# Norm statistics combined on GpSimd in place of VectorE, and GpSimd's large fills placed behind VectorE's first parts

## The diff under test

The variance and mean of a norm are no longer made by `bn_aggr` on VectorE. `bn_stats` leaves mean and sum of squared deviations of the even and the odd channels apart; GpSimd now combines these itself: difference of the two means (`apart`), its square, a quarter of it (`between`); sums of means and of squares (`both`), from which the negated mean and the variance within plus epsilon (`within`); and `between` plus `within`. That makes nine instructions in `deviations` in place of four. `statistics` on VectorE now waits until GpSimd has used the statistics of the sequence before. The last sequence's two norms, in the tail, keep their aggregations.

In the head GpSimd waits for the second low part (`low[1]`) ahead of the fills of `vals[0]`, `k_st[1]` and `vals[1]`; TensorE turns x ahead of the bias, and VectorE copies its half of `xT` ahead of the bias's columns. All five tables of steps are new. The diff, whole but for the declarations of the five new tiles and semaphores of each norm:

```diff
--- before.py
+++ after.py
@@ -82,11 +82,11 @@
 ROW_DMAS = P // 32
 
 
-PE_AT = {'xT': 2, 'q': 5, 'k': 8, 'v': 13, 'proj': 16, 'x1T': 29, 'kT': 33, 'r': 36, 'kv': 39}
-ACT_AT = {'xT': 3, 'q': 5, 'q_full': 5, 'k': 8, 'k_full': 10, 'q_mid': 10, 'v': 13, 'k_mid': 14, 'norm2': 7, 'norm2b': 19, 'norm1': 22, 'norm1b': 23, 'share0': 29, 'share1': 29, 'share2': 30, 'share3': 30, 'kT': 33, 'r': 36}
-DVE_AT = {'aggregates2': 2, 'rows1': 7, 'rden1': 8, 'ynT': 13, 'add1': 16, 'stats1': 18, 'stats1b': 17, 'aggregates1': 18, 'rows0': 28, 'rden0': 35, 'gated': 39, 'stats2': 1}
-POOL_AT = {'deviations2': 4, 'q_rest': 4, 'k_rest': 11, 'q_low': 11, 'yn1': 9, 'k_low': 15, 'residual': 36, 'deviations1': 17, 'mix1': 27, 'mix0': 31, 'yn0': 39, 'squares': 34, 'add2': 37}
-SP_AT = {'q_high': 2, 'k_high': 2, 'q_mid': 2, 'q_low': 7, 'k_mid': 13, 'k_low': 13, 'store': 18, 'x_res': 25, 'x_in': 33}
+PE_AT = {'xT': 1, 'q': 5, 'k': 9, 'v': 13, 'proj': 16, 'x1T': 29, 'kT': 33, 'r': 36, 'kv': 39}
+ACT_AT = {'xT': 1, 'q': 5, 'q_full': 5, 'k': 10, 'k_full': 10, 'q_mid': 9, 'v': 13, 'k_mid': 15, 'norm2': 7, 'norm2b': 17, 'norm1': 23, 'norm1b': 26, 'share0': 29, 'share1': 29, 'share2': 30, 'share3': 30, 'kT': 33, 'r': 36}
+DVE_AT = {'rows1': 7, 'rden1': 8, 'ynT': 13, 'add1': 16, 'stats1': 17, 'stats1b': 17, 'rows0': 28, 'rden0': 32, 'gated': 39, 'stats2': 1}
+POOL_AT = {'deviations2': 2, 'q_rest': 5, 'k_rest': 12, 'q_low': 14, 'yn1': 7, 'k_low': 14, 'residual': 34, 'deviations1': 18, 'mix1': 30, 'mix0': 32, 'yn0': 39, 'squares': 33, 'add2': 37}
+SP_AT = {'q_high': 2, 'k_high': 8, 'q_mid': 4, 'q_low': 18, 'k_mid': 18, 'k_low': 19, 'store': 33, 'x_res': 27, 'x_in': 19}
 MX_BANKS, EX_BANKS = 3, 3
 
 
@@ -212,6 +212,11 @@
         mv = [sb(f"mv{i}", [P, NT, 2]) for i in range(2)]
         var_eps = [sb(f"var_eps{i}", [P, NT]) for i in range(2)]
         rstd = [sb(f"rstd{i}", [P, NT]) for i in range(2)]
+        apart = [sb(f"apart{i}", [P, NT]) for i in range(2)]
...
         neg_mean = [sb(f"neg_mean{i}", [P, NT]) for i in range(2)]
         shift = [sb(f"shift{i}", [P, NT]) for i in range(2)]
 
@@ -265,6 +270,11 @@
         xres_ready = sem("xres_ready")
         bn = [sem("bn1"), sem("bn2")]
         mean_var = [sem("mean_var1"), sem("mean_var2")]
+        apart_ready = [sem("apart_ready1"), sem("apart_ready2")]
...
         var_ready = [sem("var_ready1"), sem("var_ready2")]
         rstd_ready = [sem("rstd_ready1"), sem("rstd_ready2")]
         neg_mean_ready = [sem("neg_mean_ready1"), sem("neg_mean_ready2")]
@@ -549,15 +559,15 @@
             pe.wait_ge(idle_ready, 1)
             turn_idle(7)
             pe.wait_ge(ident_ready, 2)
+            pe.wait_ge(xin_loaded[0], 16)
+            for half in range(2):
+                for t in half_tiles(half):
+                    last = pe.transpose((sh_ps, ex_ps[0])[half][:, t * P:(t + 1) * P], x_in[0][:, t, :], ident[:, :])
+                last.then_inc(x_turned[half], 1)
             pe.wait_ge(b_rows_ready, 10)
             for i in range(4):
                 last = pe.transpose(pv_ps[:, i:i + 1], b_turn[:, i, :], ident[0:1, 0:1])
             last.then_inc(b_turned, 1)
-            pe.wait_ge(xin_loaded[0], 16)
-            for half in range(2):
-                for t in half_tiles(half):
-                    last = pe.transpose((sh_ps, ex_ps[0])[half][:, t * P:(t + 1) * P], x_in[0][:, t, :], ident[:, :])
-                last.then_inc(x_turned[half], 1)
             pe.wait_ge(xT_first, 2)
             for i, w in enumerate(w_first):
                 pe.wait_ge(w_first_ready, 3 * i + 3)
@@ -881,15 +891,9 @@
 
             def statistics(i, b, src, tiles):
 
+                wait(dve, var_ready[i], b)
                 for t in tiles:
                     dve.bn_stats(stats[i][:, t, :], src[:, t, :]).then_inc(bn[i], 1)
-
-            def aggregates(i, b):
-
-                wait(dve, rstd_ready[i], b)
-                wait(dve, bn[i], b * NT + NT)
-                for t in range(NT):
-                    dve.bn_aggr(mv[i][:, t, :], stats[i][:, t, :]).then_inc(mean_var[i], 1)
 
             def attention_added(step_b, b):
                 wait(dve, xres_ready, b + 1)
@@ -955,10 +959,10 @@
             dve.wait_ge(w_in_loaded, 16)
             for i in range(2):
                 first_order(w_first[i][:, :], w_in[:, i * C:(i + 1) * C], w_first_ready)
+            dve.wait_ge(x_turned[1], 1)
+            dve.tensor_copy(xT[:, HALF:T], ex_ps[0][:, HALF:T]).then_inc(xT_first, 1)
             dve.wait_ge(b_turned, 1)
             dve.tensor_copy(b_cols[:, :], pv_ps[:, 0:4]).then_inc(b_cols_ready, 1)
-            dve.wait_ge(x_turned[1], 1)
-            dve.tensor_copy(xT[:, HALF:T], ex_ps[0][:, HALF:T]).then_inc(xT_first, 1)
             first_rests(0)
             first_rests(1)
             first_lows(0)
@@ -990,8 +994,6 @@
                     denominators(b, 0)
                 if b >= 2 and at == DVE_AT["stats2"]:
                     ffn_statistics(b - 2)
-                if b >= 2 and at == DVE_AT["aggregates2"]:
-                    aggregates(1, b - 2)
                 if has_prev(b):
                     if at == DVE_AT["rows1"]:
                         rows_back(b - 1, 1)
@@ -1005,15 +1007,12 @@
                         attention_statistics(b, b - 1, (0, 1))
                     if at == DVE_AT["stats1b"]:
                         attention_statistics(b, b - 1, (2, 3))
-                    if at == DVE_AT["aggregates1"]:
-                        aggregates(0, b - 1)
                     if at == DVE_AT["gated"]:
                         ffn_gated(b, b - 1)
 
 
             last_b = NB - 1
             ffn_statistics(last_b - 1)
-            aggregates(1, last_b - 1)
             dve.wait_ge(pv_done, GROUPS)
             dve.wait_ge(yn_done, 2 * NB - 1)
             for half in range(2):
@@ -1147,10 +1146,21 @@
 
             def deviations(i, b):
 
-                wait(pool, mean_var[i], b * NT + NT)
+                even, odd = stats[i][:, :, 1:3], stats[i][:, :, 4:6]
+                wait(pool, bn[i], b * NT + NT)
                 wait(pool, (x1_done, o_done)[i], b * NT)
-                pool.tensor_scalar(var_eps[i][:, :], mv[i][:, :, 1], EPS, None, ALU.add).then_inc(var_ready[i], 1)
-                pool.tensor_scalar(neg_mean[i][:, :], mv[i][:, :, 0], -1.0, None, ALU.mult).then_inc(neg_mean_ready[i], 1)
+                pool.tensor_tensor(apart[i][:, :], stats[i][:, :, 1], stats[i][:, :, 4], ALU.subtract).then_inc(apart_ready[i], 1)
+                pool.tensor_tensor(both[i][:, :, :], even, odd, ALU.add).then_inc(both_ready[i], 1)
+                wait(pool, apart_ready[i], b + 1)
+                pool.tensor_tensor(apart_sq[i][:, :], apart[i][:, :], apart[i][:, :], ALU.mult).then_inc(apart_sq_ready[i], 1)
+                wait(pool, both_ready[i], b + 1)
+                pool.tensor_scalar(neg_mean[i][:, :], both[i][:, :, 0], -0.5, None, ALU.mult).then_inc(neg_mean_ready[i], 1)
+                pool.tensor_scalar(within[i][:, :], both[i][:, :, 1], 1.0 / C, EPS, ALU.mult, ALU.add).then_inc(within_ready[i], 1)
+                wait(pool, apart_sq_ready[i], b + 1)
+                pool.tensor_scalar(between[i][:, :], apart_sq[i][:, :], 0.25, None, ALU.mult).then_inc(between_ready[i], 1)
+                wait(pool, between_ready[i], b + 1)
+                wait(pool, within_ready[i], b + 1)
+                pool.tensor_tensor(var_eps[i][:, :], between[i][:, :], within[i][:, :], ALU.add).then_inc(var_ready[i], 1)
                 wait(pool, var_ready[i], b + 1)
                 pool.tensor_tensor(rstd[i][:, :], var_eps[i][:, :], exponent[:, :], ALU.pow).then_inc(rstd_ready[i], 1)
                 wait(pool, neg_mean_ready[i], b + 1)
@@ -1201,6 +1211,7 @@
             pool.wait_ge(mask_ready, 1)
             pool.affine_select(out=mask_wide[:, T - P:T], in_=mask_wide[:, T - P:T], compare_op=ALU.is_ge,
                                fill=MASKED, base=0, pattern=[[-1, P]], channel_multiplier=1).then_inc(mask_ready, 1)
+            pool.wait_ge(low[1], 1)
             values_prepared(0)
             pool.memset(k_st[1][:, :, :].bitcast(U32), 0).then_inc(k_zeroed, 1)
             values_prepared(1)
@@ -1254,7 +1265,7 @@
                 for half in range(2):
                     tiles = half_tiles(half)
                     here = slice(tiles.start, tiles.stop)
-                    pool.wait_ge(mean_var[i], last_b * NT + tiles.stop)
+                    pool.wait_ge(mean_var[i], tiles.stop)
                     pool.tensor_scalar(var_eps[i][:, here], mv[i][:, here, 1], EPS, None, ALU.add
                                        ).then_inc(var_ready[i], 1)
                     pool.wait_ge(var_ready[i], last_b + half + 1)
```

More of the change, by code:

```diff
@@ L214, in block_kernel @@
         rstd = [sb(f"rstd{i}", [P, NT]) for i in range(2)]
+        apart = [sb(f"apart{i}", [P, NT]) for i in range(2)]
+        apart_sq = [sb(f"apart_sq{i}", [P, NT]) for i in range(2)]
+        both = [sb(f"both{i}", [P, NT, 2]) for i in range(2)]
```

(15 more changed lines are left out.)

## What the kernel has to compute

```python
q, k, v = split(x @ w_attn + b_attn)                 # 16 heads of 8 channels
y  = softmax(causal(q @ k.T / sqrt(8))) @ v
x1 = layernorm(x + y @ w_proj + b_proj)              # first norm
xp = x1 moved by one position
r  = sigmoid((mu_r * x1 + (1 - mu_r) * xp) @ W_r.T)
k2 = square(relu((mu_k * x1 + (1 - mu_k) * xp) @ W_k.T))
out = layernorm(x1 + r * (k2 @ W_v.T))               # second norm
layernorm(x) = (x - mean(x)) / sqrt(var(x) + 1e-5)   # over the 128 channels
```

## Baseline

| | |
|---|---|
| median of 3 runs | 330.85 us (329.65 to 331.15) |
| the profiled execution's own time | 329.82 us |
| its span, from the first to the last instruction | 328.0 us |
| mean granted TensorE clock | 0.962 |

### Profiler output for the unedited kernel

How to read it: one execution, slowest core, us unless ns; L and a number is a source line. 1 busy time by engine, 2 the same in 40 slices (tenths; PEclk the granted TensorE clock), 3 DMA queues, 4 the chain that set the end, 5 groups by cost and what they waited for, 6 DMA issues and landing times.

```text
span 328.0 us, 7818 instructions
## 1 busy us (share of the span) xinstructions
PE 284.1 (87%) x2450; PEld 117.7 (36%) x2450; DVE 286.8 (87%) x1292; ACT 251.8 (77%) x504; POOL 211.8 (65%) x356
## 2 busy tenths in 40 slices
PE   3848887999899979997999889988999798969872
PEld 1502332334344424442353335342534243312441
DVE  7579888999999999999999999999899899961375
ACT  1202797779897989798979898998889896689440
POOL 8300284648587857887688758874987488455832
PEclk9975799999999999999999999999999999997997
DMA  2072051214110521144113411243104310011011
GB/s 84 8 168 70 7 142 52 64 47 121 53 47 8 151 81 35 34 119 116 34 36 99 134 33 35 58 125 87 33 24 129 83 36 1 3 35 33 2 32 32
DMA packets 32939, 20.43 MB, mean 62 GB/s; under 512 B 7297, under 2 KB 32898, under 8 KB 32898
## 3 DMA queue, kind: packets, MB, share of 16 engines
q1 hardware_dynamic: 31394, 19.08, 21.8%
q10 hardware_dynamic: 1504, 0.85, 1.1%
HBM read 4.72 MB, written 2.10 MB: 21 GB/s over the span
## 4 chain that ended last, share of the span: by engine, by line
DVE 40%; POOL 27%; issue 16%; PE 6%; ACT 5%; SPq 3%; DMA 2%; POOLq 0%; DVEq 0%; ACTq 0%
DVE masked L851 25%; POOL probs L1104 10%; POOL mixT L1169 5%; POOL x_res L1145 2%; POOL rstd L1155 2%; POOL kact L1173 2%; DVE stats L885 2%; ACT probs L675 2%; ACT x L719 2%; DVE mv L892 2%; DVE y_rows L869 2%; DVE h L898 1%; DVE ynT L880 1%; SPq L317 1%; DVE m_max L851 1%
## 5 line engine op out<-in xcount | busy, mean ns | idle before, releaser
L851 DVE CUSTOM_DVE_ANT_0 masked<-mx_ps,mask_wide 128x384 f32<-128x384 f32 (+3 forms) x512 | 217.5, 481 | 8.3 <-PE mx_ps L485 7.8
L675 ACT ACTIVATE probs<-ex_ps 128x512 f32<-128x512 f32 x320 | 172.9, 607 | 29.7 <-PE ex_ps L500 29.3
L485 PE MATMUL mx_ps<-k_st,q_st 64*128 64x384 bf16 (+3 forms) x512 | 108.7, 312 | 13.9 <-DMA k_st<-k_part 6.9
L500 PE MATMUL ex_ps<-q_st,k_st 64*128 64x128 bf16 (+3 forms) x512 | 103.0, 304 | 10.7 <-DMA q_st<-m_turn 6.1
L1104 POOL TENSOR_SCALAR_AFFINE_SELECT probs<-probs 128x512 f32<-128x512 f32 x128 | 80.1, 639 | 34.7 <-ACT probs L675 34.1
L516 PE MATMUL pv_ps<-probs,vals 128*32 128x512 f32 (+3 forms) x1024 | 95.6, 447 | 3.1 <-DVE y_rows L869 2.1
L500 PEld LDWEIGHTS ex_ps<-q_st,k_st 64*128 64x128 bf16 x512 | 33.0, 94 | 96.1 <-ACT probs L675 66.0
L485 PEld LDWEIGHTS mx_ps<-k_st,q_st 64*128 64x128 bf16 x512 | 34.1, 95 | 34.3 <-DVE m_max L851 16.9
L851 DVE DVE_READ_ACCUMULATOR2_ANT m_max<- 128x1 f32 x512 | 42.3, 83 | 0.0
L516 PEld LDWEIGHTS pv_ps<-probs,vals 128*32 128x32 f32 x1024 | 20.6, 108 | 32.9 <-issue 23.9
L1112 POOL CAST m_part<-m_max 128x16 bf16<-128x16 f32 x32 | 6.3, 198 | 30.6 <-DVE m_max L851 30.6
(11 more groups left out here) (143 smaller groups left out, 347.2 us busy)
## 6 DMA issues: line engine op xcount, KB each, us to landing
q_st<-q_part SPq DMA_DIRECT2D x42, 128.0 KB
k_st<-k_part SPq DMA_DIRECT2D x42, 128.0 KB, 2.4
x_in<-in_L_attn_x_dram SPq DMA_DIRECT2D x8, 256.0 KB, 2.9
q_st<-m_turn SPq DMA_DIRECT2D x128, 2.0 KB
x_res<-in_L_attn_x_dram SPq DMA_DIRECT2D x8, 256.0 KB, 2.8
out_dram<-o_sb SPq DMA_DIRECT2D x7, 256.0 KB, 2.6
q_st<-q_part SPq DMA_DIRECT2D x4, 96.0 KB
k_st<-k_part SPq DMA_DIRECT2D x4, 96.0 KB, 3.1
```

The costliest lines, as they stand in the source:

```text
L485: last = mm(ps[:, at:at + n], q_st[b % 2][side, slot, t * P:(t + 1) * P], k_st[b % 2][side, slot, 0:n], start=True, stop=True)
L500: last = mm(ps[:, at:at + n], k_st[b % 2][side, slot, t * P:(t + 1) * P], q_st[b % 2][side, slot, t * P:T], start=True, stop=True)
L675: act.activation(dst, src, ACT.Exp, scale=SCALE).then_inc(exp_done, 1)
L851: last = dve.tensor_tensor_reduce(out=masked[unit % len(masked)][:, at:at + n], in0=mx_ps[unit % MX_BANKS][:, at:at + n], in1=mask_wide[:, ...
```

## Expected

The prediction took VectorE to bound the full sequences, with GpSimd handing over too late twice in each. From 329.82 us, -3.8 (head) and -1.3 (sequences) gave 324.7, and 325.7 against the median; range 322 to 329.5.

## Timing with the edit

The kernel now needs 1.5% less time.

| | before | changed | ratio (95% interval) |
|---|---|---|---|
| median of 4 runs | 330.89 us | 326.06 us (324.93 to 326.69) | 0.985 (0.982 to 0.988) |
| profiled execution (span) | 329.82 (328.0) | 326.69 (324.9) | |

The changed kernel is 4.8 us faster. The forecast was 325.7 us, range 322 to 329.5, faster with a chance of 0.79: the time came as forecast, 0.4 us beside it. Its two terms did not come at the sizes given, and the two errors nearly cancel; that it came so close is in part luck.

What follows compares the result with a forecast made beforehand.

Steps and rivals of the forecast that it cites:

- Its two terms: The forecast's two savings: 3.8 us in the head and 1.3 us over 6.5 sequences.
- The head, -3.8 forecast: Head: fills moved behind VectorE's first copies, first product near 7.4 us in place of 11.19; ends 3.3 and 4.7 us.
- Eight aggregations off VectorE, 0.65 us a sequence: Sequences: VectorE works 0.65 us less in each, at most 4 us in 6.5 sequences.
- What is late next is VectorE itself: Turn at 197.27: GpSimd's split comes 0.6 us earlier, the 0.47 wait goes, and VectorE is next late.
- Five more instructions per norm, 1.25 us: GpSimd's norms: 0.95 to 1.6 us more each, 1.25 taken; hand-over 0.3 later behind the first norm, about 0 behind the second.
- -0.2 per sequence, -1.3 in all: Sequences: +0.3 at one hand-over, -0.47 at another, over 6.5 sequences; bounds -7.3 and +4.2 us.
- The queues, 0 with bounds of 0.7: SyncE's reordered DMAs of q, k and maxima: from -0.7 to +0.7 us, taken as 0.
- The tail, 0: Tail: fewer aggregations ahead save nothing, and GpSimd's added 1.25 us lies in its 2.00 us of idle time: 0.
- The head doesn't move: Rival: head copies are slow for another reason than the fills, or their wait is replaced; 329.5 us, chance 0.13.
- All realised: Rival: all of VectorE's freed time is gained in the sequences as hand-overs keep up; about 321 us, chance 0.17.
- The new place of the fills holds the reductions: Rival in the head: a fill delays VectorE's first reductions, 1.9 us back; 327.6 us, within the forecast's chance of 0.55.
- GpSimd becomes the bound: Rival: added GpSimd instructions make hand-overs behind both norms late, 1.1 us a sequence; 334 us, chance 0.08.

Runs made afterwards that it cites:

- the second profile of the changed kernel: The changed kernel itself, unaltered, run again on the same chip as other runs: 325.45 us, 0.984.
- the order alone: Kernel before, with only x turned ahead of the bias and copied first, the fills where they were: 330.84 us against 330.78.
- the head alone: Kernel before with only the new head (fills later, x turned first), run twice: 327.08 us against 331.94, 0.984; 325.60 against 330.82, 0.986.
- All but the head: Changed kernel with the old fills and old order of the turns; new norm and step tables kept: 329.79 us against 331.94, 0.996.
- the experiment: Changed kernel with four small GpSimd instructions per norm in place of nine, the odd channels' statistics left out: 323.52 us, 0.976.
- the old tables: Changed kernel (new head, new norm) with the step tables of before: 333.77 us, 1.007.

## Review

### Why the prediction was right, point by point

- **The head, -3.8 forecast.** Right in its mechanism, too small by 0.6 us: the first product at 6.75 where 7.4 was given, because the weight copies end at 6.36 (given: 6.5 to 7.0), with x long turned, and the copy of x behind them at 6.70 (given: 7.4 at the latest). Its lower end, 3.3, is out; its upper end, 4.7, named the product at 1.98 us, and that is what the second profile of the changed kernel has (5.46 to the first exponentials). The fills start at 13.49 (given: 14.1) and hold nothing, as taken. The Trainium skill, SBUF — State Buffer, section Who interferes with whom, which the prediction weighed here, lets a copy in a two-port mode be blocked for a whole GpSimd instruction, and an operation with at most one SBUF input outside these modes not. The rows agree on both sides: copies between two SBUF tiles last as long as the fill (1.91 beside 1.80), reductions with one PSUM and one SBUF input don't (0.69). No run here shows which mode the copies ran in. Not seen: part of the gain can be given back at once. S0 is 0.4 to 1.4 us longer than before in most profiles with the new head. The granted clock goes with it. From windows of 1 us the clock is back at 1.00 at about 34.4 us in the changed kernel and at 37.2 in before, 5.3 and 3.7 us after the first exponentials. Over the fourteen profiles S0 is 10.9 to 11.2 us where this lag is 3.7 to 4.2, 11.4 to 12.2 at 4.8 to 7.7, and 12.1 to 12.5 at 8.1 to 8.9. The longest, 12.53, is the order alone, with the fills where they were; so it is the clock that S0 follows, not the head as such. The clock was not changed by itself. As a whole the head gives more than 3.8: alone it gained 4.9 and 5.2 us by the medians. So the term is about 1 us too small, and the sequences' term is as much too large.
- **Eight aggregations off VectorE, 0.65 us a sequence.** The size was right (0.55 by the window rows). The step that failed is what follows it in the prediction, "What is late next is VectorE itself": it took the engine with the highest busy share for the bound and ranked the others behind it by their waits before one event. Next late were the scores. They are in no row that I showed, because in the one sequence that I read VectorE never waited for them; in four of the other five full sequences of before it did, 0.2 to 1.0 us each. The rows that I showed could have warned too: TensorE's 32.68 us of work in the earlier trace rows lie 0.44 under VectorE's.
- **Five more instructions per norm, 1.25 us.** Measured 1.13 (2.97 against 1.84): right. The norm starts 4.10 us ahead of the turn behind it (181.72 and 185.82) where it started 2.98 ahead (186.46 and 189.44), so 1.1 earlier against 0.95 given. The idle time before that turn is 0.37 us, not over 1: VectorE has waited 0.45 for the scores just before (184.75), the two together are 0.82. The wait at the turn of 197.27 is gone as forecast.
- **-0.2 per sequence, -1.3 in all.** The sum is -0.17, so -1.1. Mis-sized: -0.03 in a sequence without a late DMA and -0.24 over all seven by the profiles, 0 by the comparison of the changed kernel with the head alone. All but the head gives 1.4 us by the ratio, but not here: in the last sequence, where some executions keep the full clock.
- **The queues, 0 with bounds of 0.7.** Right as a sum, wrong as a reason: SyncE's queue is a limit in some sequences (34.88 and 34.86 us, with the first score product waiting 0.93 and 0.89 us for k's last transfer). Before had such waits too, in sequences other than the one read (1.43 us at 258.20).
- **The tail, 0.** By its work right; the 0.98 us of the profile are the clock's, and other executions of kernels with these tables don't have them.
- **The rivals.** "The head doesn't move" is out. "All realised" is out too: VectorE's time came free and the sequences are as long as before. "The new place of the fills holds the reductions" is out by the 0.69 us beside the last fill. "GpSimd becomes the bound" was right about a part: GpSimd's small instructions do cost (0.3 to 0.6 us in a sequence without a late DMA, by the experiment), and with the old tables they cost 0.65 to 0.83 us at the full clock, the rival having said 1.1; the tables, which the prediction counted as mere moves, are what keeps that out.

What stays open: which of TensorE's order, GpSimd's hand-overs and SyncE's queue bounds a sequence. GpSimd or TensorE alone, made lighter, gives 0.3 to 0.6 us in the sequences that neither the clock nor, for GpSimd, a late DMA stretches; in the others k's last transfer sets when the first product starts. So they seem to lie within some tenths of each other; a run with two made lighter at once was not made.

### What to carry to other kernels

Where four engines are each busy over 80% of a loop, the busiest is not the bound by that alone: before counting on its freed time, look in every pass of the loop, not in one, which engine or DMA would be next, and test it by putting the work back for nothing. A wait that the profile puts down to nothing can still be a transfer; compare its end with the landings. A cheap-looking fill on GpSimd deserves its place as much as a long operation: behind VectorE's first small copies it was free here, beside them it stretched each to its own length, at the one time when everything hung on them. Work moved to another engine and the order that makes room for it are one change; taken singly here each half costs 4 to 7 us.

### What the hardware showed that was not expected

- A VectorE copy of 0.14 us from PSUM takes 1.24 us where the engine's earlier copies are held by a fill (9.60, with the order alone). It ends at 10.84 together with these, which fits a place in the queue behind them.
- With fills back to back each one holds the small copies that run beside it for its own length, so a train of them pays again with every fill: 1.91 us for a copy that takes 0.16 alone.
- Executions of the changed kernel differ by 1.1 us in the last sequence, where the mean granted clock over 4 us is 0.71 in one and stays at 1.00 in the other, and by 1.8 us in one product at a granted clock of 1.00 in both. The same tail is 1.0 to 1.3 us longer in those programs' profiles in which its clock drops.
- Every wait of TensorE for the first score product of a sequence that the profile puts down to "issue" (over 0.5, at most 1.7 us) ends 0.09 to 0.10 us after k's last transfer has landed, in all profiles here that have such a wait.
